# Two PSUM banks for turned P, Q products over two steps, and the causal mask added by VectorE

### What is the reference?

```python
q = jnp.dot(x, Wq).reshape(b, t, H, HD).transpose(0, 2, 1, 3)      # x: (4, 2048, 4096); H = 32, HD = 128
kv = jnp.dot(x, Wkv).reshape(b, t, G, 2, HD).transpose(2, 3, 0, 1, 4)
k, v = (kv[:, 0], kv[:, 1])                                        # then repeated over the 4 heads of a group
scores = jnp.einsum('bhqd,bhkd->bhqk', q, k)
scores = jnp.where(causal[None, None], -jnp.inf, scores)
weights = jax.nn.softmax(scores * (1.0 / HD ** 0.5), axis=-1)
ctx = jnp.einsum('bhqk,bhkd->bhqd', weights, v)
y = jnp.dot(ctx.transpose(0, 2, 1, 3).reshape(b, t, d), Wo) + bo
x = layernorm(x + y)
x = layernorm(x + x @ W.T + bias + lora(x))
```

### What was edited?

- The mask is no longer added by a product of the identity with the mask into the scores. `masked` on VectorE adds it in place in PSUM, over the last 256 columns of the piece, ahead of `shifted`; both heads' second and third pieces have one.
- From its fifth task on Q uses one PSUM bank instead of two, up to step 57 the other one is a second bank for turned P, and groups of turned P alternate between the two. From step 58 on there is one.
- A task of Q (32 products) spans two steps: 22 products behind the scores 3 to 5 of one step, ten behind 0 and 1 of the next. Before, all 32 stood in one step, over all six pieces.
- Of the six copies of turned P in a step ScalarE makes five (all but group 4); before, each engine made three.
- VectorE's order in a step is set anew around the adds.

```diff
@@ -188,8 +188,12 @@
         def s_ps(n):
             return P[n % 2]
 
+        def q_bank(n):
+            return n % 2 if n < 5 else 0
         def q_ps(n):
-            return P[2][:, (n % 2) * 512:(n % 2) * 512 + 512]
+            return P[2][:, q_bank(n) * 512:q_bank(n) * 512 + 512]
 
 
         bank = [P[i][:, 512 * u:512 * u + 512] for i in (2, 0, 1, 3) for u in range(2)]
@@ -199,7 +203,12 @@
         PV_SMALL = P[3][:, 0:256]
         PV_BIG = P[3][:, 256:512]
 
-        TURN = P[3][:, 512:1024].bitcast(BF16)
+        TURN = [P[i][:, 512:1024].bitcast(BF16) for i in (2, 3)]
+        ONE_BANK = 58
+        def turn_bank(d, g):
+            return TURN[g % 2 if d < ONE_BANK else 1]
 
 
         def step_tiles(d):
@@ -343,8 +352,10 @@
                     if n < 2:
                         t.wait_ge(S["a_kv"], 2 * NXT)
                         t.wait_ge(S["v_kv"], 2 * NXT)
+                    elif n < 5:
+                        t.wait_ge(S["a_q"], n - 1)
                     else:
-                        t.wait_ge(S["a_q"], n - 1)
+                        t.wait_ge(S["a_q"], n)
                     out = q_ps(n).rearrange("p (s c) -> p s c", s=2)
                     for kc in range(DC):
                         mm = t.matmul(out, wq[h % 2][:, kc * 128:(kc + 1) * 128], xm[:, 2 * hf:2 * hf + 2, kc, :],
@@ -365,8 +376,11 @@
             def wide(gb, j, kc):
                 i = TILES[j]
                 if kc == 0:
-                    if gb == 0 and j < 2:
+                    if gb == 0 and j == 0:
                         t.wait_ge(S["a_q"], 64)
+                    elif gb == 0 and j == 1:
+                        t.wait_ge(S["v_pt"], ONE_BANK)
                     elif gb == 0 and j < 6:
                         t.wait_ge(S["v_s"], 384)
                     elif gb == 0:
@@ -449,15 +463,23 @@
             def turned(d, g):
                 cls, k0, nk = groups(d)[g]
                 p = p_small[cls // 2] if cls % 2 == 0 else p_big[cls // 2]
+                if d == 0 and g == 0:
+                    t.wait_ge(S["mask"], 16)
                 t.wait_ge(S["v_p"], 4 * d + cls + 1)
-                if g == 0 and d >= 1:
-                    t.wait_ge(S["v_pt"], 3 * d)
-                elif 1 <= g <= 3:
-                    t.wait_ge(S["a_p"], 3 * d + g)
-                elif g >= 4:
-                    t.wait_ge(S["v_pt"], 3 * d + g - 3)
+                if d == 0 and g == 0:
+                    t.wait_ge(S["a_q"], 4)
+                if d < ONE_BANK and g == 0:
+                    t.wait_ge(S["v_pt"], d)
+                elif d < ONE_BANK:
+                    t.wait_ge(S["a_p"], 5 * d + g - 1)
+                elif g == 5:
+                    t.wait_ge(S["v_pt"], d + 1)
+                else:
+                    t.wait_ge(S["a_p"], 5 * d + g)
                 for k in range(nk):
-                    mm = t.transpose(TURN[:, k * 128:(k + 1) * 128], p[:, (k0 + k) * 128:(k0 + k + 1) * 128],
+                    mm = t.transpose(turn_bank(d, g)[:, k * 128:(k + 1) * 128], p[:, (k0 + k) * 128:(k0 + k + 1) * 128],
                                      mask[:, 256:384])
                 mm.then_inc(S["t_p"], 1)
 
@@ -467,15 +489,14 @@
                 sb, ss = step_tiles(d)
                 if small_one:
                     tile, out, pt = ss, PV_SMALL, pt_small[d % 2]
-                    t.wait_ge(S["a_p"], 3 * d + 1)
-                    t.wait_ge(S["v_pt"], 3 * d + 1)
+                    t.wait_ge(S["a_p"], 5 * d + 4)
 
                     if d >= 1:
                         t.wait_ge(S["a_ctx"], 2 * d)
                 else:
                     tile, out, pt = sb, PV_BIG, pt_big[d % 2]
-                    t.wait_ge(S["a_p"], 3 * d + 3)
-                    t.wait_ge(S["v_pt"], 3 * d + 3)
+                    t.wait_ge(S["a_p"], 5 * d + 5)
+                    t.wait_ge(S["v_pt"], d + 1)
                     t.wait_ge(S["a_ctx"], 2 * d + 1)
                 for kc in range(2 * tile + 2):
                     mm = t.matmul(out, kv[:, g // 4, g % 4, 1, kc * 128:(kc + 1) * 128], pt[:, kc * 256:(kc + 1) * 256],
@@ -496,13 +517,8 @@
                     t.wait_ge(S["a_q"], 4 * p + 4)
                 for w0 in range(0, nk, 512):
                     w1 = min(nk, w0 + 512)
-                    masked = c % 3 != 0 and w1 == nk
                     mm = t.matmul(s_ps(n)[:, w0:w1], qb[p % 2][hh][:, tile * 128:(tile + 1) * 128],
-                                  kv[:, g // 4, g % 4, 0, k0 + w0:k0 + w1], start=True, stop=not masked)
-                if c % 3 != 0:
-                    if n == 1:
-                        t.wait_ge(S["mask"], 16)
-                    mm = t.matmul(s_ps(n)[:, nk - 256:nk], mask[:, 256:384], mask[:, 0:256], start=False, stop=True)
+                                  kv[:, g // 4, g % 4, 0, k0 + w0:k0 + w1], start=True, stop=True)
                 mm.then_inc(S["t_s"], 1)
 
             q = q_products()
@@ -510,8 +526,11 @@
             for d in range(64):
                 for c in range(6):
                     scores(d, c)
-                    if d < 59:
-                        some(q, (4, 4, 6, 6, 4, 8)[c])
+                    if d < 59 and c >= 3:
+                        some(q, (8, 6, 8)[c - 3])
+                    elif 1 <= d <= 59 and c < 2:
+                        some(q, 5)
                     elif d >= 60 and c in (0, 1, 3, 4):
                         kc = 4 * (d - 60) + (0, 1, 3, 4).index(c)
                         wide(0, 0, kc)
@@ -601,7 +620,7 @@
                 if d >= 2:
                     sc.wait_ge(S["t_pv"], 2 * (d - 2) + (1 if cls % 2 == 0 else 2))
                 dst = pt[:, k0 * 256:(k0 + nk) * 256].rearrange("p (k u c) -> p k u c", u=2, c=128)[:, :, cls // 2, :]
-                sc.copy(dst, TURN[:, 0:nk * 128].rearrange("p (k c) -> p k c", c=128)).then_inc(S["a_p"], 1)
+                sc.copy(dst, turn_bank(d, g)[:, 0:nk * 128].rearrange("p (k c) -> p k c", c=128)).then_inc(S["a_p"], 1)
 
             def exp_row(d, cls):
                 sb, ss = step_tiles(d)
@@ -625,6 +644,8 @@
                     turned_out(d - 1, 0)
                 if d >= 2:
                     ctx_out(d - 2, True)
+                if 1 <= d <= 59:
+                    q_out(4 + d)
                 if d >= 1:
                     turned_out(d - 1, 1)
                 exp_row(d, 0)
@@ -633,15 +654,19 @@
                 exp_row(d, 1)
                 if d >= 2:
                     ctx_out(d - 2, False)
+                if d >= 1:
+                    turned_out(d - 1, 3)
                 exp_row(d, 2)
+                if d >= 1:
+                    turned_out(d - 1, 5)
                 exp_row(d, 3)
-                if d < 59:
-                    q_out(5 + d)
             turned_out(63, 0)
             ctx_out(62, True)
             turned_out(63, 1)
             turned_out(63, 2)
             ctx_out(62, False)
+            turned_out(63, 3)
+            turned_out(63, 5)
             ctx_out(63, True)
             ctx_out(63, False)
 
@@ -698,11 +723,21 @@
                     v.tensor_copy(kv[:, :, t, 1, kc * 128:(kc + 1) * 128],
                                   kv_acc(i, 2 + u).rearrange("p (g c) -> p g c", g=2)).then_inc(S["v_kv"], 1)
 
+            def masked(d, c):
+                nk = pieces(d)[c][3]
+                last = s_ps(6 * d + c)[:, nk - 256:nk]
+                v.wait_ge(S["t_s"], 6 * d + c + 1)
+                v.tensor_tensor(last, last, mask[:, 0:256], ALU.add).then_inc(S["v_m"], 1)
             def shifted(d, c):
                 hh, tile, k0, nk, cls = pieces(d)[c]
                 n = 6 * d + c
                 col = (d % 2) * 4 + cls
-                v.wait_ge(S["t_s"], n + 1)
+                if c % 3 == 0:
+                    v.wait_ge(S["t_s"], n + 1)
+                else:
+                    v.wait_ge(S["v_m"], 4 * d + (1, 2, 0, 3, 4)[c - 1])
 
                 if cls == 0 and d >= 1:
                     v.wait_ge(S["a_exp"], 4 * (d - 1) + 3)
@@ -745,38 +780,39 @@
                 if d >= 2:
                     v.wait_ge(S["t_pv"], 2 * (d - 2) + (1 if cls % 2 == 0 else 2))
                 dst = pt[:, k0 * 256:(k0 + nk) * 256].rearrange("p (k u c) -> p k u c", u=2, c=128)[:, :, cls // 2, :]
-                v.tensor_copy(dst, TURN[:, 0:nk * 128].rearrange("p (k c) -> p k c", c=128)).then_inc(S["v_pt"], 1)
+                v.tensor_copy(dst, turn_bank(d, g)[:, 0:nk * 128].rearrange("p (k c) -> p k c", c=128)).then_inc(S["v_pt"], 1)
+            v.wait_ge(S["mask"], 16)
             for d in range(64):
                 shifted(d, 0)
                 if d >= 1:
                     inverse(d - 1, 2)
+                masked(d, 1)
+                if d >= 1:
+                    normed(d - 1, 2)
                 shifted(d, 1)
                 if d >= 1:
-                    normed(d - 1, 2)
                     inverse(d - 1, 3)
-                shifted(d, 2)
+                masked(d, 2)
                 if d >= 1:
```

(12 more changed lines are left out.)

### What does the profiler show before the change?

One profiled execution on the slowest core, in us unless ns is written; L12 is line 12 of the kernel. 1 busy time (PEld: TensorE's weight loads), 2 busy tenths in 40 slices (PEclk: granted clock), 3 DMA queues, 4 the chain that ended last, 5 costly groups with the idle time before them and its releaser, 6 DMA issues.

```text
span 2338.1 us, 40002 instructions; the slowest of 8 cores (2329.4 to 2338.1 us)
## 1 busy us (share of the span) xinstructions
PE 2254.5 (96%) x15040; PEld 1366.7 (58%) x15040; DVE 959.1 (41%) x2066; ACT 624.8 (27%) x1014; POOL 237.9 (10%) x448
## 2 busy tenths in 40 slices
PE   4999999999999999999999889999999899999997
PEld 3888888865666666666666544444444544444443
DVE  0000000007767767767667733222225523333334
ACT  0000000006666665666666630000002300000003
POOL 1000000000000000100000101111110111111110
PEclk8999999999999999999999999999999999999998
DMA  9999999522232222332222229666663455555568
GB/s 159 166 170 170 168 171 168 94 34 42 38 52 40 37 37 37 46 47 37 37 37 37 37 42 193 118 116 117 117 116 54 67 81 83 79 79 83 84 87 290
DMA packets 78088, 214.49 MB, mean 92 GB/s; under 512 B 8784, under 2 KB 11984, under 8 KB 71376
## 3 DMA queue, kind: packets, MB, share of 16 engines
q0 software_dynamic: 63936, 174.19, 48.8%
q1 hardware_dynamic: 13968, 37.76, 5.2%
HBM read 369.30 MB, written 16.78 MB: 165 GB/s over the span
## 4 chain that ended last, share of the span: by engine, by line
PE 93%; DMA 3%; DVE 1%; issue 1%; ACT 1%; POOL 0%; DVEq 0%; ACTq 0%; POOLq 0%
PE P L387 37%; PE P L350 19%; PE P L332 9%; PE P L335 9%; PE P L460 6%; PE P L481 5%; PE P L500 5%; DMA arena<-xs 2%; PE P L505 1%; DMA arena<-wo 1%; PE P L438 1%; PE P L396 1%; PE P L423 1%; DMA arena<-wt 0%; DVE arena L798 0%
## 5 line engine op out<-in xcount | busy, mean ns | idle before, releaser
L387 PE MATMUL P<-arena 128*128 128x512 bf16 x4096 | 910.1, 381 | 13.6 <-DMA arena<-wo 8.8
L387 PEld LDWEIGHTS P<-arena 128*128 128x128 bf16 x4096 | 400.0, 98 | 494.1 <-issue 24.9
L350 PE MATMUL P<-arena 128*128 128x512 bf16 x2048 | 500.0, 379 | 0.7 <-DVE arena L698 0.7
L618 ACT ACTIVATE arena<-arena 128x256 bf16<-128x256 f32 (+7 forms) x256 | 321.7, 1257 | 236.0 <-PE P L460 132.8
L350 PEld LDWEIGHTS P<-arena 128*128 128x128 bf16 x2048 | 200.3, 98 | 204.6 <-issue 0.9
L805 DVE TENSOR_TENSOR arena<-P,arena 128x512 f32<-128x512 f32 x128 | 88.4, 691 | 525.2 <-PE P L396 275.1
L332 PE MATMUL P<-arena 128*128 128x256 bf16 x1984 | 223.3, 274 | 5.9 <-DMA arena<-xs 5.9
L335 PE MATMUL P<-arena 128*128 128x256 bf16 x1984 | 221.7, 273 | 0.0
L460 PEld LDWEIGHTS P<-arena 128*128 128x128 bf16 x2304 | 157.6, 98 | 106.7 <-issue 34.8
L698 DVE CAST arena<-P 128x256 bf16<-128x256 f32 x64 | 27.2, 425 | 462.9 <-PE P L335 414.5
L332 PEld LDWEIGHTS P<-arena 128*128 128x128 bf16 x1984 | 194.9, 98 | 29.3 <-issue 6.1
(11 more groups left out here) (54 smaller groups left out, 1182.7 us busy)
## 6 DMA issues: line engine op xcount, KB each, us to landing
arena<-xs POOLq DMA_DIRECT2D x31, 2048.0 KB, 47.5
arena<-wq POOLq DMA_DIRECT2D x128, 256.0 KB, 6.0
arena<-wt POOLq DMA_DIRECT2D x128, 256.0 KB, 4.5
arena<-wo POOLq DMA_DIRECT2D x120, 256.0 KB, 3.9
arena<-xo SPq DMA_DIRECT2D x64, 256.0 KB, 8.0
out<-arena SPq DMA_DIRECT2D x16, 1024.0 KB, 8.7
arena<-wkv POOLq DMA_DIRECT2D x4, 1024.0 KB, 22.8
arena<-xs POOLq DMA_DIRECT2D x4, 512.0 KB, 25.7
```

The costliest lines, as they stand in the source:

```text
L350: mm = t.matmul(out, wq[h % 2][:, kc * 128:(kc + 1) * 128], xm[:, 2 * hf:2 * hf + 2, kc, :], start=(kc == 0), stop=(kc == DC - 1))
L387: mm = t.matmul(bank[j], ctx[:, kc, i * 128:(i + 1) * 128], w, start=(kc == 0), stop=last)
L618: sc.activation(dst[:, 0:n], src[:, 0:n], AF.Exp, bias=mx[:, col:col + 1], scale=-1.0, accum_out=ls[:, col:col + 1]).then_inc(S["a_exp"], 1)
```

### What were the times without the change?

| what | before |
|---|---|
| time, median of 3 runs | 2340.48 us |
| time of the profiled execution | 2340.12 us |
| span of its slowest core (core 3) | 2338.1 us |
| TensorE (PE) busy | 2254.5 us, 96% |
| VectorE (DVE) busy | 959.1 us, 41% |
| ScalarE (ACT) busy | 624.8 us, 27% |
| mean granted TensorE clock of core 3 | 0.988 |

### What did the forecast say?

TensorE was taken to bound the attention steps. From 2340 us, 28 us of mask products come off and 7 us are added in the last and first steps: 2319 us, between 2303 and 2343.

### What happened to the run time?

The edit saved 0.98% of the run time.

The kernel takes 2317.67 us (median of 4 runs, 2317.07 to 2318.74) against 2340.48 us: a ratio of 0.9902, 95% interval 0.9885 to 0.9919, a gain of 1.0%. The forecast was 2319 us. Some executions of the kernels here fell into a slower state of the chip; they are left out of all times and comparisons.

What follows compares the result with a forecast made beforehand.

Steps and rivals of the forecast that it cites:

- The mask products cost 0.11 us each, 28 us in all: Attention steps, TensorE: four mask products in each of 64 steps leave the path, 0.11 us each, saving 28 us.
- VectorE and ScalarE stay below TensorE: Attention steps: added work is off the path; VectorE rises to about 10.1 us, ScalarE to 9.9, of 12.9 a step.
- The second bank and the new place of Q cover the longer way from a score to its maximum: Attention steps: each TensorE wait gets about one more slot, some 2 us, which should cover the way through the add.
- The way to the other side: Full kernel: late add and maximum for the two score buffers stop TensorE 0.9 us each step (58 us), giving 2370 us.
- The last steps lose some 5 us, the first 2 us: Last five or six steps: little filler, VectorE and ScalarE set the pace, some 5 us; first step loses early fillers, about 2.
- The sum: Whole kernel: 2340 - 28 + 7 = 2319 us, from mask products removed and losses in the last and first steps.

### Why was the prediction right?

In this part the full steps are those that products of Q fill, the last steps the five or six behind them; both are read on core 6 where no other core is named.

**The mask products cost 0.11 us each, 28 us in all.** Right, and the main cause of the gain. The prediction took the price from the distance of two starts and not from the record of 273 ns. With the mask products put back on TensorE in the kernel after, and no adds, it took 2344.6 us instead of 2317.7, and its full steps became 25.2 us longer for 236 products, 0.107 us each.

**VectorE and ScalarE stay below TensorE.** Right: estimated at 10.1 and 9.9 us of a step of 12.9 (78% and 77%), measured at 77% and 75% of a full stretch in which TensorE was busy 230.00 of 230.00 us. The add was put at 0.42 us and takes 0.43.

**The second bank and the new place of Q cover the longer way from a score to its maximum.** Right that the room is needed, wrong in what it covers. With the adds alone in the old layout (one bank for turned P, a Q task in one step) the kernel took 2368.7 us, slower than before, and TensorE did not wait for a maximum in the full steps; it waited 66 times, 30.3 us by the profile's list of waits, for VectorE's copy of turned P, which stood in VectorE's order behind an add and its score. With one bank in the new layout the kernel took 2399.3 us, with 64 waits for ScalarE's copy. So the bank for turned P was the place at risk. The two parts belong together: the gain needs the mask off TensorE and the room for turned P. The adds without the room took 2368.7 us, the room without the adds 2344.6. Of the room, the second bank is shown to be needed; how much the place of Q adds to it was not tried by itself.

**The way to the other side, a TensorE that stands in every step.** It did not happen, but it is real: with one bank for turned P in all steps the full steps are 82 us longer, 1.4 us in each of 59, against the 0.9 us that the prediction named. It was put down to the two score buffers and came at the bank for turned P.

**The last steps lose some 5 us, the first 2 us.** The first step lost 1.7 us, in two waits for a maximum (1.4 and 0.3 us). The last ones grew by 6.9 us, on core 1 by 7.6; the cut between full and last steps lies 14 products or 1.6 us later in after, so for the same work they grew by 8.5. The reason given, that VectorE and ScalarE set the pace there, is too broad: neither is busy throughout, and the time went into an order. ScalarE copies group 5 of turned P ahead of the last exponential and waits 3.00 us for it. With groups 3 and 5 copied by VectorE from step 58 on the kernel took 2313.3 us, and the last steps fell from 85.7 to 78.5 us on core 1, although VectorE had more to do.

**The sum.** Full steps 817.5 to 788.5 us, last steps 77.3 to 84.2 us, together -22.1 us; the time moved by -22.8. For the same work the full steps lost 30.6 us: 25.2 by the mask products and 7.1 by something that the forecast had at nothing, less the 1.7 us of the first step. The 7.1 us come with the banks, the place of Q and the copies, since with the mask products put back the full steps are, for the same work, still 5.4 us shorter than before, the first step's loss included. They are gaps of TensorE too short for the list of waits, which the prediction's reading that it stands still only in the last steps passed over. One of them in the kernel before, on core 1: four products of Q are through at 1301.21 (0.215 us each), and the turning behind them starts 0.19 us later, with no wait listed.

```profile
1300.35 1.03 PE L350 MATMUL P<-arena 128*128 128x512 bf16 x4
1301.40 0.61 PE L460 MATMUL P<-arena 128*128 128x128 bf16 x8
```

Counted by the distances of starts on core 6, the full steps of before have, behind the first step, 29 such gaps of at most 0.25 us ahead of a turning, 4.5 us, and 17 behind one, 2.2 us. With the mask products put back, and in after, none of the first kind is left. They are gone as well with three copies of turned P on each engine, so the copies do not close them; whether the bank or the place of Q does was not tried.

So the forecast came within 1.5 us partly by luck: it left out these 7 us, and it had the last steps lose 5 us, less 2 for the mask products that it counted there, where they lost 8.5 in all. The copies given to ScalarE were no part of the gain: with three on each engine in all steps the kernel took 2312.7 and 2313.4 us.

### What carries over to other kernels?

Price an instruction of a pipelined engine by the distance between starts, and look for the room it needs elsewhere before it is moved: the cheap add on an engine with idle time made the kernel 25 us slower (1.1%) where it delayed a copy that empties the only bank, although it had freed the limiting engine; with the bank doubled and Q's products moved it delayed nothing. Removing work from the limiting engine shortens the time that its neighbours have to empty buffers; a buffer that was just deep enough before may not be after: with the mask left out of the kernel before and nothing put in its place, the full steps became 20.7 us shorter and not by the 25.2 that their 236 mask products cost. Look at the first and last steps by themselves: an order that hides a wait in full steps shows it where the filling work has run out.

### What did the runs show of the hardware?

The granted clock of TensorE fell in the last steps of after: 0.92 over the 85.70 us of core 1, 0.98 in the like stretch of before and 0.96 with three copies of turned P on each engine from step 58 on. In slices of 2 us it is 0.50 from 1292 to 1294, from 1316 to 1318 and from 1344 to 1348 us. The second of these falls in the timeline of after:

```profile
1313.10 0.27 PE L482 MATMUL P<-arena 128*128 128x128 bf16 x2 [0.66 <-ACT arena L623]
...
1315.41 1.01 PE L482 MATMUL P<-arena 128*128 128x128 bf16 x8 [1.64 <-ACT arena L623]
1316.22 1.06 PE L520 MATMUL P<-arena 128*128 128x512 bf16 x2
1317.07 1.06 PE L401 MATMUL P<-arena 128*128 128x512 bf16 x2
...
1329.79 0.59 PE L520 MATMUL P<-arena 128*128 128x512 bf16 x2
1330.22 0.59 PE L401 MATMUL P<-arena 128*128 128x512 bf16 x2
```

Two products of 512 columns take 0.85 us at 1316.22 and 0.43 at 1329.79: the lower of the two levels, 1.2 GHz, against 2.4. Ahead of the turning at 1315.41, the first group at the lower level, the engine had waited 0.66 and 1.64 us. Not every such wait did this: behind one of 1.72 us, at 1329.35, the products ran at the higher level. Where the clock falls, the waits cost more than their own length: the 482 products of the last steps are busy for 65.63 us here and for 63.66 with three copies on each engine from step 58 on. The Trainium skill's page "TensorE: Matmul & The Clock Gate" describes such a case in "A second HAM failure mode: psum-queue depth-cycling", where short idle times between groups of products make the clock swing between its levels; the three falls and the mean of 0.92 agree with it.
